# One-hot comparisons of the edge layer in halves, and the sum of ring and fill as another instruction

**Trace summary.** The page is one execution under the profiler, slowest core; times in us unless marked ns, Lnnn a source line. Parts: engine busy times, 40 slices in busy tenths (PEclk is TensorE's granted clock), DMA queues, the critical chain, the costliest instruction groups (busy, mean ns, idle before and its releaser), DMA issues. The chain is left out here.

```text
span 13823.2 us, 233225 instructions
## 1 busy us (share of the span) xinstructions
PE 7002.3 (51%) x71417; PEld 4956.3 (36%) x71417; DVE 9047.4 (65%) x17848; ACT 5933.8 (43%) x10705; POOL 7837.2 (57%) x7194
## 2 busy tenths in 40 slices
PE   2266666656666663998899999700000000000066
PEld 1254445544455452554555555400000000000055
DVE  5388888888888886344444334466666666666585
ACT  0144444444444443776777677422222222222201
POOL 5677777777777773111111111377777777777700
PEclk9866666666666666998999899755555555555598
DMA  7333333333333333886688588422222222222297
GB/s 309 142 111 113 116 117 112 112 112 112 112 121 112 112 108 100 264 267 209 210 267 262 174 263 267 148 74 63 65 66 64 65 66 63 63 66 63 72 346 242
DMA packets 1274254, 1978.93 MB, mean 143 GB/s; under 512 B 256937, under 2 KB 987918, under 8 KB 1268737
## 3 DMA queue, kind: packets, MB, share of 16 engines
q1 hardware_dynamic: 867553, 1059.78, 24.1%
q10 hardware_dynamic: 174288, 612.09, 11.9%
q0 software_dynamic: 231664, 297.80, 7.6%
HBM read 1167.21 MB, written 815.55 MB: 143 GB/s over the span
## 5 line engine op out<-in xcount | busy, mean ns | idle before, releaser
L632 POOL DMA_INDIRECT RF<-tab_edge_b,idx x3125 | 3551.1, 1136 | 1016.5 <-issue 948.4
L1180 POOL DMA_INDIRECT records<-RF,idx x3125 | 3140.5, 1005 | 984.7 <-issue 984.7
L1737 ACT ACTIVATE X<-bk 128x392 uint8<-128x392 f32 x4000 | 1773.8, 495 | 1580.8 <-PE bk L1897 1570.8
L685 DVE TENSOR_TENSOR HM<-iota_b,eqw 128x2048 bf16<-128x2048 bf16 x2000 | 2206.4, 1103 | 342.7 <-PE bk L1897 198.6
L1897 PE MATMUL kp<-HM,ident_b 128*128 128x98 bf16 x3125 | 275.1, 282 | 3822.1 <-DVEq L1646 3822.1
L1897 PE MATMUL bk<-HM 128*128 128x98 bf16 x16000 | 1517.6, 249 | 1356.1 <-DVE HM L685 755.7
L876 POOL DMA_INDIRECT agg<-RF,lastT x372 | 538.9, 1449 | 2851.6 <-ACT RF L808 2760.8
L769 PE MATMUL tp<-HM,RF 128*64 128x512 bf16 x12276 | 2001.1, 379 | 8.3 <-ACT HM L728 2.6
L1897 PEld LDWEIGHTS bk<-HM 128*128 128x128 bf16 x16000 | 1089.8, 117 | 1780.5 <-issue 1712.2
L1897 PEld LDWEIGHTS kp<-HM,ident_b 128*128 128x128 bf16 x3125 | 251.4, 142 | 3846.6 <-issue 3846.6
L775 PE MATMUL om<-HM,RF 128*64 128x512 bf16 x6138 | 1439.9, 379 | 0.0
(11 more groups left out here) (362 smaller groups left out, 14819.6 us busy)
## 6 DMA issues: line engine op xcount, KB each, us to landing
dst_f<-counts SPq DMA_DIRECT2D x465, 512.0 KB, 4.6
RF<-first_rows SPq DMA_DIRECT2D x250, 800.0 KB
counts<-X ACTq DMA_DIRECT2D x250, 784.0 KB
records<-RF ACTq DMA_DIRECT2D x88, 1960.0 KB, 8.2
RF<-records SPq DMA_DIRECT2D x220, 784.0 KB, 5.3
crow<-counts SPq DMA_DIRECT2D x279, 512.0 KB, 4.6
first_rows<-RF ACTq DMA_DIRECT2D x25, 4000.0 KB, 54.4
edge_rows<-RF ACTq DMA_DIRECT2D x125, 800.0 KB, 8.0
```

The lines of the kernel that those rows point to most:

```text
L632: e.indirect_dma_start(out=ring[:, r, j, :], out_offset=None, in_=table[:, :], in_offset=bass.IndirectOffsetOnAxis(ap=idx[:, r, j:j + 1], ...
L685: return e.tensor_tensor(to[:, 0:n, :].rearrange("p k (q h) -> p k q h", h=2), iota_b[:, 0:m].rearrange("p (q h) -> p q h", h=2).unsqueeze ...
L1180: e.indirect_dma_start(out=records[:, :], out_offset=bass.IndirectOffsetOnAxis(ap=idx2[:, r, j:j + 1], axis=0), in_=msgs[MSG_OF[r]][:, j, ...
L1737: e.activation(staged[u].rearrange("p (r k) -> p r k", k=P)[:, :, k:k + 4], bk[s % 2][:, 0:4 * TILES].rearrange("p (k r) -> p r k", k=4), ...
```

**Timings so far.**

- profiled execution: 13,824.89 us, span 13,823.2 us
- 1,500 to 4,500 us, inside the edge layer: VectorE busy 2,623.0 us, GpSimd 2,348.0, TensorE 1,822.8, ScalarE 1,320.3
- granted TensorE clock there: 0.65
- comparison, 128x2048 bf16 (edge layer): 1,240 ns of one
- comparison, 128x1568 bf16: 967 ns
- fill step / maximum step, 128x64 f32: 280 / 273 ns
- sum of ring and fill, L1424, 128x1600 f32 tensor_tensor: 1,813 ns
- tensor_tensor L417 / scalar_tensor_tensor L427, both 128x448 f32: 625 / 625 ns

**Task.**

```python
h = jnp.maximum(_layernorm(x, axis=-1), 0.0)
x_i, x_j = h[dst], h[src]
edge_features = jnp.concatenate([x_i, x_j - x_i], axis=-1)
m = jax.nn.relu(edge_features @ W1 + b1) @ W2 + b2
out = jax.ops.segment_max(m, dst, num_segments=x.shape[0])
x = x + jnp.where(jnp.isfinite(out), out, jnp.zeros_like(out))
# layers 2 to 4: sums of h[src] over dst, with degrees of both, and dense 64 x 64 products
...
```

**Change tried.** Every comparison of `hist_batch` and `count_batch` is issued as two, over the first and the second half of its columns, with a `yield` after each. `slot0` gives each half one step of the woven work where a whole comparison had two or three: one fill step in the opening batches; one maximum step after each half in the later ones, and a fill step after every other half. `batched` is incremented by the last half. The sum of ring and fill becomes (ring + 0.0) + fill in a `scalar_tensor_tensor` over flattened operands.

```diff
+            def halves_of(oh, twice, m, last):
+                n = twice.shape[1]
+                for a, c in ((0, n // 2), (n // 2, n)):
+                    ins = row_onehots(e, oh[:, a:c, :], twice[:, a:c, :], m)
+                    if last and c == n:
+                        ins.then_inc(sem("batched"), 1)
+                    yield
+
             def hist_batch(b, h):
                 wait(e, "banked", b * CW - (4 if h == 0 else 0))
                 gate(e)
                 for oh, a, m in ((ohq, 0, P), (ohr, 1, TILES)):
-                    last = row_onehots(e, oh[h], lane_keys[:, a, HIST[h].start:HIST[h].stop, :], m)
-                    if a == 1:
-                        last.then_inc(sem("batched"), 1)
-                    yield
+                    yield from halves_of(oh[h], lane_keys[:, a, HIST[h].start:HIST[h].stop, :], m, a == 1)
...
                 for oh, a, m in ((ohq, 0, P), (ohr, 1, TILES)):
-                    last = row_onehots(e, oh[v % 2], kb[:, r % 2, a, v * VS:(v + 1) * VS, :], m)
-                    if a == 1:
-                        last.then_inc(sem("batched"), 1)
-                    yield
+                    yield from halves_of(oh[v % 2], kb[:, r % 2, a, v * VS:(v + 1) * VS, :], m, a == 1)
...
-                loop_chain(e.tensor_tensor(ring[:, r, :, :], ring[:, r, :, :], fill[:, r, :, :], ALU.add))
+                loop_chain(e.scalar_tensor_tensor(out=flat(ring[:, r, :, :]), in0=flat(ring[:, r, :, :]), scalar=0.0,
+                                                  in1=flat(fill[:, r, :, :]), op0=ALU.add, op1=ALU.add))
...
                 for h in range(2):
                     for _ in hist_batch(b, h):
-                        several(filling, 2)
+                        several(filling, 1)
                 for _ in count_batch(b, r, 0):
-                    several(filling, 2)
+                    several(filling, 1)
...
                     for v in range(2 * q + 1, min(2 * q + 3, VB)):
-                        for _ in count_batch(b, r, v):
+                        for n, _ in enumerate(count_batch(b, r, v)):
                             several(taking, 1)
-                            several(filling, 1)
-                            several(taking, 1)
+                            if n % 2 == 0:
+                                several(filling, 1)
```

**Predicted.** VectorE was taken to set the pace; cuts less the opening's gain made +0.5 to +0.9 us a block, times 125 blocks +60 to +115 us, 13,880 to 13,935 us. Likeliest 13,900 us, range 13,800 to 13,955.

**Effect.** Change in run time: +0.41%.

The kernel with the change takes 13,869.78 us (median of 8 runs, 13,858.27 to 13,883.45), the kernel before 13,811.12 us (8 runs beside it): a ratio of 1.0041, 95% interval 1.0030 to 1.0052, or 58.7 us more. The span of the profiled execution is 13,866.4 us. VectorE has 20,348 instructions instead of 17,848, which is 20 more in each of 125 blocks, and is busy for 9,139.9 us.

The account below looks back on a forecast made before the run.

Parts of the forecast that it names:

- the 14 comparisons of the seven later count batches: Comparisons after the first count batch: small steps already alternate, so cutting wins nothing back; +0.9 us a block.
- The step that VectorE sets the pace: In the edge layer, VectorE was said to set the pace, busy for 33 us of a block of about 37.6 us.
- The term of the opening: Six comparisons at a block's head: cuts cost +0.4 us, parting six pairs of fill steps gives back up to 0.8 us.
- The upper end of the sum: Balance per block if none of the opening's gain counts: +0.9 us, against +0.5 us if it counts whole.
- The sum of ring and fill: The addition of ring and fill was to keep its time: at 128x448 both forms take 625 ns.
- The strongest counter-case: Halves' fixed cost hidden, opening's 0.8 us whole, GpSimd feeding VectorE sooner: about 100 us saved, 13,720 us; faster by over 0.2%: 0.14.
- sets nothing directly: GpSimd in the edge layer: nearly as busy as VectorE, which never waits for its gathers, so no direct limit.

**Why the prediction was right, and where its sum was not.**

**The main cause of the longer time, as predicted: a cut costs VectorE, which sets the pace, a fixed 0.06 us, and in the later count batches nothing gives it back.** The prediction took this from start-to-start times of uncut comparisons and had +0.9 us a block for the 14 comparisons of the seven later count batches. Measured, two comparisons of 1,024 elements take 1.20 us where one of 2,048 took 1.13 to 1.15, and with only these batches cut a block inside an iteration takes 0.92 us more from its first count comparison on, and the kernel takes 13,901.82 us against 13,835.02 (ratio 1.0048, 1.0031 to 1.0065). The 0.92 us are 0.066 us for each of 14 cuts; the two stretches that hold four cuts and nothing else grew by 0.22 us each, 0.055 us a cut, and the rest is mostly a wait for TensorE's products that grew by 0.15 us a block inside an iteration. With the halves placed next to each other and the old order of the small steps kept, the block takes 37.51 us where it took 36.28 uncut, 0.06 us for each of 20 cuts: the cuts alone do it.

The Trainium skill ("VectorE: DVE Perf Modes", section "The TRN2 errata — SBUF-src ops pay a fixed extra latency per instruction") gives a VectorE instruction 58 cycles at 0.96 GHz beside its elements, which makes an estimate of 0.06 us for a cut; the trace agrees, with 0.055 to 0.066 us for each.

**The step that VectorE sets the pace held.** Cut or not, with TensorE's batches coming 0.4 us later or not, the long stretches of a block followed VectorE's own instructions: 6.95 us with the batches late and nothing cut, 7.0 us in the kernel before, 7.2 to 7.3 us with the change.

**The term of the opening was mis-sized.** The prediction gave the six comparisons at the head of a block +0.4 us and expected up to 0.8 us back from parting dependent fill steps. Inside an iteration none of that reached the block: from the first histogram comparison to the first count comparison it was 5.90 us instead of 5.68, of which VectorE waited 0.75 us instead of 0.32. So its own work there did become 0.2 us shorter, and the wait took that and more. The first count comparison waits there for TensorE's first histogram, and with one fill step behind each half the batch that starts this histogram comes 0.2 us later. That this is the limit was shown by the opposite move: with the first batch's two comparisons ahead of its four fill steps, and VectorE doing 0.1 us more of its own, the stretch shrank to 5.43 us and the kernel took 13,777.92 us against 13,813.71. With the opening alone cut the kernel stayed the same (ratio 1.0004, 0.9995 to 1.0014), since the stretches ahead of it and behind it were 0.08 and 0.05 us shorter.

**The upper end of the sum has a slip.** The prediction had +0.5 us a block if the opening's gain counts whole and +0.9 if none of it does. The first is 0.9 + 0.4 - 0.8; but with no gain its own terms give 0.9 + 0.4 = 1.3 us, some 13,984 us in all, above its stated range. The measured +1.1 us inside an iteration lies between the two, where the sum done rightly has it.

**A term was missing from the sum: the start of an iteration.** An iteration of the loop is five blocks, and a jump leads back to its first. Inside an iteration the block grew by 1.1 us, which is above the +0.5 to +0.9 us that the prediction wrote down and makes some 110 us in 100 blocks. Half of that was given back where the prediction did not look: in the first block of an iteration TensorE's histogram stood still for 2.8 us in the kernel before and for 0.7 us after, VectorE's own idle time right behind the jump fell from 4.15 to 3.50 us, and that block went from 43.42 to 41.16 us, 2.26 us in each of 24 iterations, some 54 us. So 13,900 us was 30 us too high although the loss inside an iteration was larger than forecast (10 of the 30 us are the kernel before, which took 13,811 us beside the change and not the 13,821 that the prediction started from). That the two errors stood against each other, and the time fell so near, is luck. The mean over all blocks is +0.46 us, just under the bounds of the prediction, but it does not lie where the prediction had it.

**Why that stall shortened is open.** It is the same code on TensorE in all kernels. As a mean over the iterations it was long (2.4 to 3.0 us) in the kernel before, with the opening alone cut, with the sum alone changed, with the halves next to each other and with the first histogram batch ahead of its fill steps; it was short (0.5 to 0.7 us) with the whole change, with the later batches alone cut, and with the whole change but the later batches handed to TensorE as early as before. So cutting the later comparisons with small steps woven between the halves (in the last of these kernels only between those of a batch's first comparison) goes with the short stall, and cuts without that don't bring it. Two explanations fall. Batches that come later don't shorten it: with the cuts and the early handing over it was short, and with no cut but two more small steps ahead of the second comparison of each later batch it was 3.0 and 2.7 us in the two iterations in which GpSimd was still ahead. Longer gathers don't either: in those two iterations a gather took 1,290 ns, and in the kernel with that order in one block of five only it took 1,153 to 1,182 ns with a stall of 2.6 us, while after the change it was 1,157 ns with a stall of 0.7 us. Once GpSimd's lead was gone these two kernels had stalls of 0.2 to 0.8 us as well, but there TensorE's last count matmuls before the jump ended 1.6 to 7.4 us earlier against VectorE, which is another case. The Trainium skill ("Runtime: NRT & Kernel Launch", section "Instruction fetch mechanics") says that a taken branch can make an engine wait for its code to be fetched. The "issue" in front of a matmul a few instructions behind the jump fits that, and so does the gap of only 0.1 us in the iteration that no jump back precedes, but no run here shows what the engine waited for.

**The sum of ring and fill was right.** As a scalar_tensor_tensor it takes 1,820 ns instead of 1,812, and alone it changes nothing (ratio 1.0000, 0.9990 to 1.0009).

**The strongest counter-case did not come, and its reason was half seen.** It had GpSimd gain from shorter comparisons and feed VectorE sooner. GpSimd's gathers became no shorter (1,157 ns instead of 1,136), and VectorE never waited for them, before or after: their lead over VectorE was 51 to 75 us and then 66 to 76 us. But GpSimd was much closer to being the limit than "sets nothing directly" says. Merely moving two more small steps ahead of the second comparison of each later batch, with nothing cut, made a gather 1,293 ns long, used up the lead and cost 376 us.

**What to carry to other kernels.**

On an engine that sets the pace, cutting an instruction in two costs its fixed start-to-start part, and weaving pays that back only where a wait is filled that ends last; read the fixed part from two sizes of the same instruction, and look at what the next wait really waits for before counting a parted dependency as a gain. Divide a loop into the blocks inside and the block behind the jump before comparing two traces, because a mean over both hid a loss of 1.1 us and a gain of 2.3 us here. And an engine without waits that runs some tens of microseconds ahead is a limit in waiting: check how its instructions lengthen with the order of its neighbour's.

**What the runs showed of the hardware.**

A gather that GpSimd starts while VectorE is inside a comparison mostly takes longer by what is left of that comparison. In the kernel before, between 1,500 and 4,500 us, 1,110 of the 2,068 gathers start in a comparison with 0.1 to 1.1 us left until VectorE's next instruction, and their durations are 0.90 us plus that time, nine in ten of them to within 0.01 us. Another 231 start at the very beginning or end of a comparison and take 0.94 to 0.96 us. Those that start inside the sum of ring and fill take 1.56 us (71 of them). The 456 that start among the small steps take 0.94 us (0.96 at most), although 412 of them run on into the next comparison. So there a gather waits for a comparison that is already running, and not for one that starts after it. After the change 982 gathers follow the same sum, but 76 of the 670 that start among the small steps take 1.23 to 1.29 us: 68 of them start less than 0.03 us ahead of a short half and wait for it too. What a gather costs on average is then a matter of where its start falls between VectorE's instructions. The mean moved between 1,121 and 1,293 ns with what VectorE issues and in which order. The Trainium skill ("SBUF — State Buffer", section "Who interferes with whom") says that GpSimd shares its port pair with VectorE's second one, and that a `tensor_tensor` with both inputs in SBUF contends with GpSimd's reads of SBUF, where it infers that generating descriptors is not held up. That a gather waits out a running comparison, in 1,110 cases before the change, agrees with a contention between the two engines. That it doesn't wait for the fill steps, which also read two operands from SBUF (163 gathers that start inside one take 0.95 us at most), is more than the page says; whether it is the read or the write side no run here separates.
